# The up stage's first token group read from the buffers that the gate stage filled

**Profile.** One profiled execution on the slowest core, in us unless ns is written; L12 is line 12 of the kernel. 1 busy time (PEld: TensorE's weight loads), 2 busy tenths in 40 slices (PEclk: granted clock), 3 DMA queues, 4 the chain that ended last, 5 costly groups with the idle time before them and its releaser, 6 DMA issues. The chain is left out here.

```text
span 3044.3 us, 77463 instructions
## 1 busy us (share of the span) xinstructions
PE 2639.5 (87%) x24211; PEld 1425.7 (47%) x24211; DVE 2272.9 (75%) x4433; ACT 1873.1 (62%) x3765; POOL 1814.9 (60%) x1207
## 2 busy tenths in 40 slices
PE   7999688888887869999999999993999999704999
PEld 4555345555554434555555555552444444301444
DVE  8888777777775777888888888875434467698776
ACT  3444377777775436777777777774333577696333
POOL 3444489999997317999999999995000244300000
PEclk9999899999999988999999999996999999856999
DMA  8999634444445662123233233225544688797332
GB/s 306 336 334 327 225 101 131 134 128 137 133 136 183 220 216 59 54 80 89 77 115 93 78 115 94 81 78 172 182 162 165 212 267 284 261 415 290 126 116 83
DMA packets 331211, 517.07 MB, mean 170 GB/s; under 512 B 41089, under 2 KB 162817, under 8 KB 331090
## 3 DMA queue, kind: packets, MB, share of 16 engines
q1 hardware_dynamic: 327618, 508.88, 50.2%
q0 software_dynamic: 1952, 6.29, 0.7%
q10 hardware_dynamic: 1520, 0.43, 0.1%
HBM read 266.10 MB, written 194.28 MB: 151 GB/s over the span
## 5 line engine op out<-in xcount | busy, mean ns | idle before, releaser
L1359 POOL TENSOR_TENSOR cross_plo<-cross_p 128x2048 f16<-128x2048 f32 (+1 forms) x256 | 859.6, 3387 | 48.8 <-ACT cross_p L1133 48.8
L1247 DVE CUSTOM_DVE_ANT_0 cross_junk<-cross_sc,rows 128x1024 bf16<-128x1024 f32 x512 | 618.0, 1222 | 111.8 <-PE cross_sc L989 102.7
L1133 ACT ACTIVATE cross_p<-cross_st 128x512 f32<-128x512 f32 x1024 | 556.5, 595 | 212.0 <-PE cross_st L1036 211.9
L1359 POOL TENSOR_TENSOR self_plo<-self_p 128x1024 f16<-128x1024 f32 (+7 forms) x512 | 577.6, 1162 | 11.9 <-ACT self_p L1133 11.3
L1133 ACT ACTIVATE self_p<-self_st,self_strip 128x512 f32<-128x512 f32 (+3 forms) x768 | 414.3, 581 | 136.3 <-PE self_st L1034 107.8
L1247 DVE CUSTOM_DVE_ANT_0 self_junk<-self_sc,self_strip 128x1024 bf16<-128x1024 f32 (+7 forms) x512 | 371.2, 753 | 129.1 <-PE self_sc L995 129.0
L1031 PE MATMUL cross_st<-cross_qa,cross_ka 97*128 97x512 f16 x1024 | 397.2, 388 | 2.5 <-DMA cross_qa<-cross_mrow 1.4
L1036 PE MATMUL cross_st<-rows,idbig 128*128 128x512 f16 x1024 | 392.8, 384 | 0.0
L1060 PEld LDWEIGHTS cross_o<-cross_vh,cross_p 128*128 128x128 bf16 x4096 | 270.4, 97 | 77.2 <-issue 22.5
L1060 PE MATMUL cross_o<-cross_vh,cross_p 128*128 128x65 f16 x4096 | 297.7, 191 | 5.8 <-POOL cross_plo L1359 5.3
L1978 POOL TENSOR_SCALAR v_w<-v_w 128x512 f32<-128x512 f32 x96 | 59.8, 623 | 397.0 <-ACT v_w L1955 396.9
(11 more groups left out here) (275 smaller groups left out, 5901.8 us busy)
## 6 DMA issues: line engine op xcount, KB each, us to landing
self_strip<-self_strips SPq DMA_DIRECT2D x64, 516.0 KB, 3.1
scr_gate<-gt_y SPq DMA_DIRECT2D x96, 256.0 KB, 2.1
v_w<-scr_gate SPq DMA_DIRECT2D x96, 256.0 KB, 4.0
scr_h<-v_w SPq DMA_DIRECT2D x96, 256.0 KB, 4.1
j_h<-scr_h SPq DMA_DIRECT2D x48, 512.0 KB, 9.1
scr_up<-v_y SPq DMA_DIRECT2D x48, 256.0 KB
j_u<-scr_up SPq DMA_DIRECT2D x24, 512.0 KB
scr_o<-j_o SPq DMA_DIRECT2D x24, 512.0 KB, 8.7
```

What stands on the lines that cost most here:

```text
L1133: nc.scalar.activation(p32[j][:, b + q0 - a:b + q1 - a], stp[cc % 2][:, 0:q1 - q0], ACT.Exp, bias=bias, scale=SM).then_inc(expd, 1)
L1247: nc.vector.tensor_tensor_reduce(junk[slot % 2][:, 0:w], sc[slot % 2][:, 0:w], bias, 1.0, -3e38, ALU.add, ALU.max, qmax[n % 2][:, qt:qt + ...
L1359: nc.gpsimd.tensor_tensor(plo[j][:, a:z], p32[j][:, a:z], high, ALU.subtract).then_inc(lo_g, 1)
```

**Starting point.**

| what | value |
|---|---|
| time, median of 3 runs | 3043.56 us (3040.45 to 3051.13) |
| the profiled execution | 3046.03 us, its span 3044.3 us |
| PE busy over the span | 2639.5 us (87%) |
| DVE, ACT, POOL busy | 2272.9, 1873.1, 1814.9 us |
| granted TensorE clock, mean over the span | 0.948 of full speed |
| DMA, mean over the span | 170 GB/s |

**Reference program.**

```python
def act_qdq(x):                       # 16 bits, one scale for the whole tensor
    qmax = 2.0 ** 15 - 1.0
    scale = jnp.maximum(jnp.max(jnp.abs(x)) / qmax, 1e-12)
    return jnp.clip(jnp.round(x / scale), -qmax - 1.0, qmax) * scale

x = act_qdq(x)                                        # 4 x 1024 tokens, 512 wide
up = act_qdq(x @ lpbq_dequant(w_up).T)                # 1536 wide
gate = act_qdq(x @ lpbq_dequant(w_gate).T)            # 1536 wide
sig = fixed_qdq_u16(jax.nn.sigmoid(gate))
gate = act_qdq(gate * sig)
o = act_qdq(gate * up)
return o @ lpbq_dequant(w_down).T
```

**Patch.** The up stage no longer loads token group 0: its products read the two parts from row 4 of `res` (`kept`), where the gate stage left them. Row 4 is also where the up stage puts its own tile 4, so in group 0 that tile comes last (`FIRST`, `place`). The gate tiles are loaded first, and then groups 1 and 2. The 14 idle products at the up stage's start are gone; 20 stand at the end of the gate stage's PE program, into a bank of the transposes.

```diff
@@ gate_phase, PE
                                 tr.turn(nc, pe, g * KT + KT + EARLY[o], EARLY[o], xq)
+                pe.wait_ge(tr.lo_done, NG * KT + KT + 2)
+                idle_products(nc, c, tr.bank[0], 20)
@@ up_phase
+        kept = res[:, T // P * D:T // P * D + 2 * KT * GT].bitcast(F16).rearrange("p (j c) -> p j c", j=4)
+        held = T // P * D // T
+        FIRST = [o for o in range(FT) if o != held] + [held]
+
+        def place(n):
+
+            g, o = divmod(n, FT)
+            return g, FIRST[o] if g == 0 else o
...
-            g, o = divmod(n, FT)
+            g, o = place(n)
...
@@ up_phase, SP
-                load_x(0)
                 for n in range(NW - LATE):
                     load_gate(n)
                 load_x(1)
+                load_x(2)
...
-                    if o == FT - 1 and g + 2 < NG:
+                    if o == FT - 1 and 0 < g and g + 2 < NG:
                         sp.wait_ge(summed, n + 1)
                         load_x(g + 2)
@@ up_phase, PE
-                part = lambda t, g, k: t[g % 2][:, k * GT:(k + 1) * GT]
-                idle_products(nc, c, acc[0], 14)
+                def part(t, g, k):
+
+                    whole = kept[:, 0 if t is xh else 2, :] if g == 0 else t[g % 2]
+                    return whole[:, k * GT:(k + 1) * GT]
+
                 for n in range(NT):
-                    g, o = divmod(n, FT)
-                    if o == 0:
-                        pe.wait_ge(x_in[g % 2], 32 * (g // 2 + 1))
+                    g, o = place(n)
+                    if o == 0 and g > 0:
+                        pe.wait_ge(x_in[g % 2], 32 * (g // 2 + g % 2))
```

**Effect.** The kernel needs nearly the same time, 0.18% less.

The median after the change is 3037.77 us (3031.99 to 3042.29, 12 runs), and before it 3043.32 us (3038.91 to 3051.13, 12 runs). The ratio is 0.9982, with a 95% interval of 0.9974 to 0.9990: about 5.5 us less (3.0 to 7.9 us of 3043.3 us). The profiled execution took 3035.12 us, its span 3033.4 us.

A forecast was written before the change was run, and what follows sets the result against it. PE was taken to bound the up stage: 4.9 us from the earlier start, less a possible 1.9 us for the clock and some tenths for the barrier, gave 4.5 or 2.7, mean 3.8 us: 3039.7 us, 8 in 10 between 3034 and 3046.

The forecast's parts named there:

- The earlier start: Up stage's start: with the group on chip, PE's products start at about 2388.3 us instead of 2393.24, removing 4.9 us.
- The train keeps its length at the full clock: Up stage: PE's 1152 products run back to back for 248.66 us at full clock, at the same pace after the change.
- The idle products may hold the barrier up: End of the gate stage: the 20 new idle products may delay the barrier by a few tenths of a us.
- The clock stays up: Pause before the up stage: full clock has an even chance or slightly more; otherwise 3.7 us of half-speed products cost 1.9 us.
- Evictions hold PE: Up stage: two token groups crowd the gate tiles until evictions hold PE for some 3 us; no separate chance given.
- The 3.7 us after which the clock had fallen before: Pause after the gate's last product: fall delay before the change, set against 3.2 us with little PE work after it.
- half of 4.26/14 us: End of the gate stage: time of one 384-column idle product at full clock, taken as about 0.16 us.
- the slow case: Up stage: the clock falls and evictions hold PE, giving all the gain back, for a time of about 3045 us.

**Why the prediction was right.**

The main cause of the 5.5 us (3.0 to 7.9 us) is the transfer that PE no longer waits for. PE's 1152 products in the up stage, its train, run back to back, and they now start 6.7 us behind the gate's last product and no longer 11.7 to 11.8 us, in all five traces of kernels that read the first group on chip. Where the group was loaded from DRAM again and only the idle products were moved, this pause was 11.7 us and the kernel took 1.0008 (0.9998 to 1.0017) of the time before. Where the group stayed on chip and only the loads were put back into an order like the old one, a token group ahead of the gate tiles, the pause was 6.7 us and the kernel took 0.9984 (0.9975 to 0.9994), so the new order of loads is not what gained most.

Point by point:

- *The earlier start, forecast 4.9 us.* Measured 11.76 - 6.71 = 5.05 us between the first traces of the two kernels and 5.0 us between their second ones. This step held, the largest of the sum.
- *The train keeps its length at the full clock.* Held: 248.42 us against 248.44 us where the clock stayed up.
- *The idle products may hold the barrier up for some tenths of a us.* They did not: the transpose behind the barrier starts 4.71 us after the gate's last product, 4.68 us before.
- *The clock stays up with an even chance or a little more; a fall costs 1.9 us.* Two executions of the very same program showed both: in one the clock stayed at 1.00 up to the train, in the other it fell as the train began, stayed at half for some 3.4 us, and the train took 250.1 us, 1.7 us more. It fell in a third trace as well, where the loads were put in another order. One in three is less than the chance given, on few traces. The 3.7 us after which the clock had fallen before, on which the chance was built, were those of one trace: in a second trace of that kernel it fell 5.5 us after the gate's last product began, and behind the 20 idle products it fell 2.9 and 3.1 us after their end. Without the 20 idle products the train took 251.1 us, 2.7 us more, and the kernel 0.9988 (0.9977 to 0.9998) of the time before.
- *Evictions hold PE, the strongest way to a slower end.* This did not happen. ACT's first eviction came 6.5 us behind the barrier, before the change 9.5 us, so it did come sooner, and well ahead of the 10.4 us at which PE needs it. What may be the crowding by the two token groups came later: ACT waited 1.9 us for a gate tile, and the fourth eviction came 14.2 us behind the train's start, before the change 10.6 us; PE needs that one only at 18.1 us.
- *What the sum lacked: the end of the stage.* The prediction let the earlier start reach the stage's end unchanged. From PE's last product to the next quantiser the stage then needed 8.3 us in both traces after, not the 9.7 and 10.1 us of before. It is ACT more than PE that sets where this stretch ends. ACT takes the gate tiles and the evictions in turn, and in all eight traces the quantiser's transpose came 11.3 to 11.4 us after ACT began on the last gate tile. Before the change ACT waited for PE for the last time at 2494.5 us, not halfway through the train, was behind from there on, and began on that tile 1.6 us ahead of PE's last product; after it, 3.05 us ahead. The order of loads bears on it: the stretch was 7.2 to 8.7 us in the four traces with the gate tiles first and 9.0 to 10.1 us in the four with a token group first, and two traces that differ in the order alone, their trains slowed alike, are 0.7 us apart. How it does so, and the rest of the 1.4 to 1.8 us, is not settled: counted from the train's start, ACT's first gate tile came later after the change, at 3.1 us against 1.1 us.

So the forecast gain of 3.8 us was 4.9 us for the start less what a falling clock and the barrier might take. Measured were 5.0 us for the start, 1.7 us for the clock in one of two traces, nothing for the barrier, and some 1.6 us more that the stage's end gave and the sum did not have. Over all that the change touches the two traces after needed 263.4 and 265.1 us, the two before 269.9 and 270.5 us, a mean of 5.9 us less, and the medians say 5.5 us. The change is real, but 0.18% of the time: it acts once in the kernel, at one seam between two stages. The range of 3034 to 3046 us held the time before as well, so it is the pauses and the interval of the ratio, and not the time's lying in the range, that bear the prediction out. Two figures on its way are slightly off and decide nothing: half of 4.26/14 us is 0.15 and not 0.16 us, and the slow case comes by its own terms to about 3044 and not 3045 us.

The Trainium skill says in "TensorE: Matmul & The Clock Gate", section "What's actually happening", that the clock gate showed only two levels, and that one kernel shows differing counts of slow products from run to run. The traces agree: the windows of these traces show a clock of 0.50 and 1.00, or a mean where the change falls inside, and one program ran its train in 248.4 and in 250.1 us.

**What to carry to other kernels.**

When a stage ends by preparing data that the next one loads again, look whether they still lie on chip; the first work can then start at the barrier, and the buffer has only to be overwritten last. What that is worth is the wait at the seam, here 5.0 us, and it goes through to the end only as far as the engine that gains the start bounds the stage: here the last gate tile on ACT, and not PE's last product, set the stage's end. Ask also what the freed queue brings sooner for the other engines, and what PE's clock does in the new pause: one trace is not enough to tell, since the same program may fall on either side.

**What the runs showed of the hardware.**

- The clock did not follow the program alone. Behind the 20 idle products and a pause of 3.1 us with one transpose in it, it stayed up in one trace and fell in two. With eight more idle products in the pause it stayed up, in the one trace taken.
- Half clock did not always last alike: behind the 20 idle products and the 3.1 us pause the train ran at half for 3.4 us in two traces, for 5.5 us without the idle products (a pause of 6.3 us with one transpose in it), and for 5.3 us in the kernel before with the idle products moved (8.1 us with one transpose). Why is not shown.
- What a fall of the clock takes from the train isn't always what it takes from the stage: without idle products the train lost 2.7 us and the stage 1.6 us, since the stretch behind the train was shorter; in the second trace of the kernel after both lost 1.7 us.
- The start of the gate stage, ahead of which nothing was changed, lay between 2115.4 and 2119.8 us in the eight traces, so a difference of two spans (10.9 us here) can be twice what the change did.
